# Second layer's additions on VectorE, bias products moved, combined rows transposed, a third output buffer

## The diff under test

- The second layer's dense terms (group 3) are added to `acc` by VectorE, not by GpSimd.
- The combined rows of a group are read by VectorE from the bank straight into `acc` (`add_moe`); ScalarE's copy to `tmp` and GpSimd's addition are gone.
- The bias product `b2f` times gates leaves the bank of the combined rows. It has one of its own (`b2_term`), two of the three just before the first tile and one five units later, and VectorE adds it (`add_b2`).
- A combined row block is turned by `pe.transpose` instead of a product with the identity that accumulates on the bias.
- `yo` has three buffers for two; `weigh` stands 1.5 units earlier; four constants share one semaphore (`bias`).

```diff
@@ -82,7 +82,7 @@
     "w16l": 3.4,
     "w16h": 1.7,
     "raw": 2.6,
-    "weigh": 6.5,
+    "weigh": 5.0,
     "moe": 2.2,
 }
 LAG = 3
...
@@ -463,18 +466,19 @@
         M0 = [4.0 * max(s for s in range(NS0) if STEPS[s][2] == g) + 10 for g in range(NG)]
         MO = UD + 4.0
         WP = [MO + AT["weigh"] + 1.7 * i for i in range(TA)]
+        BP = [US - 0.46, US - 0.44, US + 5.1]
         for g in range(NG):
             terms.append((M0[g] + after("x2a", g), "x2", g))
         for g in range(GA):
-            terms.append((WP[4 * g + 3] + AT["moe"] + 0.2, "moe", g))
+            terms.append((WP[4 * g + 3] + AT["moe"] + 0.8, "moe", g))
         terms.sort(key=lambda x: x[0])
         where = {(k, v): i for i, (_, k, v) in enumerate(terms)}
         ys = [i for i, (_, k, _) in enumerate(terms) if k == "y"]
 
         def in_tmp(i):
 
-            gated = terms[i][1] == "y"
-            return (s_tmp if gated else s_tma), sum((k == "y") == gated for _, k, _ in terms[:i + 1])
+            mine = terms[i][1]
+            return (s_tmp if mine == "y" else s_tma), sum(k == mine for _, k, _ in terms[:i + 1])
 
         gslot = {ti: j for j, ti in enumerate(ys)}
 
...
@@ -521,7 +525,8 @@
         for i in range(NTL):
             misc.append((tpos(i), ("t", i), (t_xl, i + 1)))
         for g in range(GA):
-            misc.append((WP[4 * g] + AT["moe"], ("moe", g), in_tmp(where[("moe", g)])))
+            misc.append((WP[4 * g] + AT["moe"], ("moe", g), (s_acc, where[("moe", g)] + 1)))
+            misc.append((BP[g], ("b2", g), (s_ab, g + 1)))
         misc.sort(key=lambda x: x[0])
         HOLD = {"xa": 4.5, "moe": 7.5, "bis": 1.8, "rk": 2.0}
         mb, held = {}, [(-1e9, None), (-1e9 + 1, None)]
...
@@ -756,13 +761,8 @@
             def fn(act):
                 if i >= NTMP:
                     act.wait_ge(s_acc, i - NTMP + 1)
-                if kind == "moe":
-                    act.wait_ge(t_moe, 4 * v + 4)
-                    src = bank[mb[("moe", v)][0]]
-                else:
-                    act.wait_ge(m_x2T, v + 1)
-                    src = bank[mb[("x2T", v)][0]]
-                act.activation(tmp[:, i % NTMP, :], src[:, :], ACT.Copy).then_inc(s_tma, 1)
+                act.wait_ge(m_x2T, v + 1)
+                act.activation(tmp[:, i % NTMP, :], bank[mb[("x2T", v)][0]][:, :], ACT.Copy).then_inc(s_tma, 1)
             return fn
 
         def add(i, kind, v):
...
@@ -778,12 +778,37 @@
                 eng.tensor_tensor(a, a, tmp[:, i % NTMP, :], ALU.add).then_inc(s_acc, 1)
             return fn
 
+        def add_moe(i, g):
+
+            def fn(dve):
+                dve.wait_ge(t_moe, 4 * g + 4)
+                dve.wait_ge(s_ab, g + 1)
+                dve.wait_ge(s_acc, i)
+                a = acc[:, g * 512:g * 512 + 512]
+                dve.tensor_tensor(a, a, bank[mb[("moe", g)][0]][:, :], ALU.add).then_inc(s_acc, 1)
+            return fn
+
+        def add_b2(g):
+
+            def fn(dve):
+                dve.wait_ge(t_b2, g + 1)
+                dve.wait_ge(s_acc, max(done0[g], where[("x2", g)] + 1))
+                a = acc[:, g * 512:g * 512 + 512]
+                dve.tensor_tensor(a, a, bank[mb[("b2", g)][0]][:, :], ALU.add).then_inc(s_ab, 1)
+            return fn
+
+        for g in range(GA):
+            at("dve", BP[g] + 0.02, add_b2(g))
+
         for i, (pos, kind, v) in enumerate(terms):
             if kind == "y":
                 at("dve", pos, gated(i, v))
+            elif kind == "x2":
+                at("act", pos + AT["copied"], copied(i, kind, v))
             else:
-                at("act", pos + AT["copied"], copied(i, kind, v))
-            if i + 1 in done0.values():
+                at("dve", pos + 0.05, add_moe(i, v))
+                continue
+            if i + 1 in done0.values() or (kind == "y" and v >= NS0):
                 at("dve", pos + 0.05, add(i, kind, v))
             else:
                 at("pool", pos + AT["add"], add(i, kind, v))
...
@@ -1823,16 +1848,16 @@
                 eng.tensor_copy(xt[:, i % NX, :], o[:, 0:2 * TS]).then_inc(t_xl, 1)
 
             def dve_y(dve):
-                if i >= 2:
-                    dve.wait_ge(t_ys[i % 2], 16 * (i // 2))
+                if i >= NY:
+                    dve.wait_ge(t_ys[i % NY], 16 * (i // NY))
                 dve.wait_ge(s_m2, US + 2 * i + 2)
-                dve.tensor_scalar(yo[:, i % 2, :], bank[4 + res_of[("tile", i)] % 2][:, 0:2 * D], 1.0 / (WS * HS), None,
+                dve.tensor_scalar(yo[:, i % NY, :], bank[4 + res_of[("tile", i)] % 2][:, 0:2 * D], 1.0 / (WS * HS), None,
                                   ALU.mult).then_inc(t_yo, 1)
 
             def sp_out(sp):
                 sp.wait_ge(t_yo, i + 1)
                 sp.dma_start(scy[i * TS:i * TS + TS, :].rearrange("(z p) d -> p z d", p=128),
-                             yo[:, i % 2, :].rearrange("p (z d) -> p z d", z=2)).then_inc(t_ys[i % 2], 16)
+                             yo[:, i % NY, :].rearrange("p (z d) -> p z d", z=2)).then_inc(t_ys[i % NY], 16)
 
             at("sp", p - 1 if i < NX else tpos(i - NX) + 0.5, sp_in)
             at("pe", mpos[("t", i)], pe_t)
...
@@ -1848,8 +1873,8 @@
 
             def fn(pool):
                 if n == 0:
-                    for z in range(2):
-                        pool.wait_ge(t_ys[z], 16 * ((NTL + 1 - z) // 2))
+                    for z in range(NY):
+                        pool.wait_ge(t_ys[z], 16 * ((NTL + NY - 1 - z) // NY))
                     pool.wait_ge(t_pl, 1)
                     pool.wait_ge(s_m2, US)
                 pool.indirect_dma_start(yg[:, n, :], None, scy, bass.IndirectOffsetOnAxis(idx2[:, k, i:i + 1], 0))\
...
@@ -1873,19 +1898,22 @@
             g = i // 4
 
             def fn(pe):
-                if i % 4 == 0:
-                    o = misc_bank(pe, ("moe", g))
-                    pe.wait_ge(s_gtb[g], 16)
-                    pe.wait_ge(ld["b2f1"], 16)
-                else:
-                    o = bank[mb[("moe", g)][0]]
-                if i % 4 == 0:
-                    pe.matmul(o[:, :], b2f[:, :], gTb[:, g * 512:g * 512 + 512], start=True, stop=False,
-                              skip_group_check=True)
-                o = o[:, (i % 4) * 128:(i % 4) * 128 + 128]
+                o = misc_bank(pe, ("moe", g)) if i % 4 == 0 else bank[mb[("moe", g)][0]]
                 pe.wait_ge(t_mo, i + 1)
-                pe.matmul(o, mo[:, i % 2, :], ident[:, :], start=False, stop=(i % 4 == 3), skip_group_check=True).then_inc(t_moe, 1)
-            return fn
+                pe.transpose(o[:, (i % 4) * 128:(i % 4) * 128 + 128], mo[:, i % 2, :], ident[:, :]).then_inc(t_moe, 1)
+            return fn
+
+        def b2_term(g):
+            def fn(pe):
+                o = misc_bank(pe, ("b2", g))
+                pe.wait_ge(s_gtb[g], 16)
+                if g == 0:
+                    pe.wait_ge(ld["bias"], 64)
+                pe.matmul(o[:, :], b2f[:, :], gTb[:, g * 512:g * 512 + 512], start=True, stop=True).then_inc(t_b2, 1)
+            return fn
+
+        for g in range(GA):
+            at("pe", mpos[("b2", g)], b2_term(g))
 
         for i in range(TA):
             at("pool", MO + 1.6 * i, gather(i, 0))
...
```

More of the change, by code:

```diff
@@ L93 @@
 NX = 3
+NY = 3
 MID = {
@@ L254, in build_adaln_ffn @@
         xt = sb("xt", [128, NX, 2 * TS], F16)
-        yo = sb("yo", [128, 2, 2 * D])
+        yo = sb("yo", [128, NY, 2 * D])
         mo1 = sb("mo1", [128, 2, D])
@@ L332, in build_adaln_ffn @@
         t_yo = sem("t_yo")
-        t_ys = [sem(f"t_ys{i}") for i in range(2)]
+        t_ys = [sem(f"t_ys{i}") for i in range(NY)]
         t_yg = [sem(f"t_yg{i}") for i in range(TA)]
@@ L337, in build_adaln_ffn @@
         t_moe = sem("t_moe")
+        t_b2 = sem("t_b2")
+        s_ab = sem("s_ab")
         s_raw = [sem(f"s_raw{i}") for i in range(2)]
@@ L992, in build_adaln_ffn @@
         at("act", -101, act_loads)
-        for name in ("b2T0", "b2T1", "b2f1", "b1f1", "gw1", "fgr", "iota8", "sort", "lang"):
+        for name in ("bias", "gw1", "fgr", "iota8", "sort", "lang"):
             load_sem(name)
@@ L998, in sp_consts @@
             for i in range(2):
-                sp.dma_start(b2T[i][:, :], t[f"b2T_{i}"]).then_inc(ld[f"b2T{i}"], 16)
-            sp.dma_start(b2f[:, :], t["b2_1"]).then_inc(ld["b2f1"], 16)
-            sp.dma_start(b1f[1][:, :], t["b1_1"]).then_inc(ld["b1f1"], 16)
+                sp.dma_start(b2T[i][:, :], t[f"b2T_{i}"]).then_inc(ld["bias"], 16)
+            sp.dma_start(b2f[:, :], t["b2_1"]).then_inc(ld["bias"], 16)
+            sp.dma_start(b1f[1][:, :], t["b1_1"]).then_inc(ld["bias"], 16)
             sp.dma_start(gw1[:, :], t["gw1"]).then_inc(ld["gw1"], 16)
@@ L1785, in dve_b2 @@
         def dve_b2(dve):
+            dve.wait_ge(ld["bias"], 64)
             for i in range(2):
-                dve.wait_ge(ld[f"b2T{i}"], 16)
                 last = dve.tensor_scalar(b2T[i][:, :], b2T[i][:, :], WS * HS, None, ALU.mult)
@@ L1914, in act_b1 @@
```

(2 more changed lines are left out.)

## The program it belongs to

```python
def _L0_ffn_ref(x, gate_weight, w1, b1, w2, b2):      # layer 1 of 2: "dense", gates by threshold
    logits = jnp.einsum('bld,ed->ble', x, gate_weight)
    kth_val = jnp.sort(logits.reshape(-1))[expert_k - 1]
    gates = logits * (logits >= kth_val)
    h = jax.nn.gelu(jnp.einsum('bld,ehd->bleh', x, w1) + b1, approximate=True)
    y = jnp.einsum('bleh,edh->blde', h, w2) + b2.T[None, None]
    return jnp.einsum('blde,ble->bld', y, gates)

def _L1_ffn_ref(x, gate_w, w1, b1, w2, b2, gamma, beta):   # layer 2: top 2 of 8 experts
    xn = layernorm(x) * gamma + beta
    w, idx = jax.lax.top_k(softmax(xn @ gate_w), 2)
    cw = sum_k(w / sum(w) * one_hot(idx, 8))
    h = jax.nn.gelu(jnp.einsum('bld,edh->eblh', xn, w1) + b1[:, None, None, :], approximate=False)
    out_e = jnp.einsum('eblh,ehd->ebld', h, w2) + b2[:, None, None, :]
    return jnp.einsum('ble,ebld->bld', cw, out_e) + x

x = x + _L0_ffn_ref(_L0_cond_ref(x, ...), ...)
x = x + _L1_ffn_ref(_L1_cond_ref(x, ...), ...)
```

## The kernel as it stood

| what | value |
|---|---|
| time, median of 3 runs (lowest, highest) | 378.47 us (377.31, 385.25) |
| the profiled execution: span | 377.3 us |
| PE busy | 345.8 us (92%) |
| DVE busy | 267.7 us (71%) |
| ACT busy | 239.5 us (63%) |
| POOL busy | 200.8 us (53%) |

### Profiler output for the unedited kernel

The page is one execution under the profiler, slowest core; times in us unless marked ns, Lnnn a source line. Parts: engine busy times, 40 slices in busy tenths (PEclk is TensorE's granted clock), DMA queues, the critical chain, the costliest instruction groups (busy, mean ns, idle before and its releaser), DMA issues.

```text
span 377.3 us, 7373 instructions
## 1 busy us (share of the span) xinstructions
PE 345.8 (92%) x2130; PEld 202.0 (54%) x2131; DVE 267.7 (71%) x780; ACT 239.5 (63%) x423; POOL 200.8 (53%) x185
## 2 busy tenths in 40 slices
PE   8998999999999999789679888959999999999982
PEld 6676654444444454345345343437998997444430
DVE  0457738877739999889988849617699985356761
ACT  1456478778777666576566645709678888656550
POOL 5699999200007766446857846810216300478874
PEclk9999999999999999999999989979999999999999
DMA  7859932620056565334435100121334324631211
GB/s 206 263 127 356 406 112 68 164 65 0 3 140 141 147 125 124 82 88 104 114 93 139 59 0 17 46 83 30 95 105 128 101 60 99 160 84 43 64 55 56
DMA packets 47456, 41.07 MB, mean 109 GB/s; under 512 B 6850, under 2 KB 41522, under 8 KB 47290
## 3 DMA queue, kind: packets, MB, share of 16 engines
q1 hardware_dynamic: 44632, 36.25, 34.5%
q0 software_dynamic: 1760, 3.71, 3.3%
q10 hardware_dynamic: 1026, 0.65, 0.6%
HBM read 28.93 MB, written 11.67 MB: 108 GB/s over the span
## 4 chain that ended last, share of the span: by engine, by line
PE 45%; POOL 20%; DVE 11%; issue 10%; DMA 7%; ACT 2%; SPq 1%; POOLq 1%; ACTq 1%; DVEq 0%
PE bank L651 9%; POOL sorted_in L1767 7%; POOL whl L1855 6%; POOL acc L778 5%; PE bank L600 4%; PE bank L602 4%; PE bank L601 4%; DMA sorted_out<-yo 2%; DVE l L710 2%; PE bank L663 2%; PE bank L662 2%; PE bank L664 2%; PE bank L577 2%; DMA mg<-in_maskt 2%; PE bank L579 2%
## 5 line engine op out<-in xcount | busy, mean ns | idle before, releaser
L686 ACT ACTIVATE h<-bank,b1f 128x512 f32<-128x512 f32 x160 | 105.0, 687 | 77.3 <-PE bank L651 65.3
L710 DVE SCALAR_TENSOR_TENSOR l<-h 128x512 f16<-128x512 f32 x118 | 89.2, 759 | 20.0 <-ACT h L698 18.1
L778 POOL TENSOR_TENSOR acc<-acc,tmp 128x512 f32<-128x512 f32 x43 | 61.8, 1438 | 64.2 <-DVE tmp L751 57.9
L651 PE MATMUL bank<-h,w 128*128 128x512 f32 x160 | 82.6, 598 | 0.0
L698 ACT ACTIVATE h<-h 128x512 f16<-128x512 f32 x108 | 67.8, 628 | 2.7
L600 PE MATMUL bank<-xh,whl 128*128 128x512 f16 x128 | 48.8, 381 | 0.0
L602 PE MATMUL bank<-xh,whl 128*128 128x512 f16 x128 | 48.7, 381 | 0.0
L601 PE MATMUL bank<-xl,whl 128*128 128x512 f16 x128 | 48.7, 381 | 0.0
L1855 POOL DMA_INDIRECT whl<-sorted_out,idx x24 | 24.8, 1035 | 31.5 <-DMA sorted_out<-yo 25.2
L680 ACT ACTIVATE h<-bank,b1f 128x256 f32<-128x256 f32 x76 | 31.4, 468 | 9.7 <-PE bank L579 6.7
L1767 POOL DMA_INDIRECT sorted_in<-xs,idx x24 | 28.9, 1202 | 15.0 <-DVE idx L1675 9.1
(11 more groups left out here) (222 smaller groups left out, 675.9 us busy)
## 6 DMA issues: line engine op xcount, KB each, us to landing
Gs<-gates SPq DMA_DIRECT2D x40, 256.0 KB, 5.0
wraw<-in_w SPq DMA_DIRECT2D x16, 512.0 KB, 3.8
sorted_in<-zer SPq DMA_DIRECT2D x14, 448.0 KB, 6.7
wraw<-sorted_in SPq DMA_DIRECT2D x19, 128.0 KB, 2.2
sorted_out<-yo SPq DMA_DIRECT2D x19, 128.0 KB, 1.9
first<-in_xtm SPq DMA_DIRECT2D x1, 1024.0 KB, 7.8
mg<-in_gbc SPq DMA_DIRECT2D x8, 128.0 KB
w<-in_w SPq DMA_DIRECT2D x8, 128.0 KB, 2.7
```

The source lines that it names most:

```text
L651: pe.matmul(o[:, :], w2[:, e, j * 128:j * 128 + 128], h32[:, u % NH, :], start=(c == 0), stop=(c == 3))\
L686: act.activation(h32[:, u % NH, :], bank[u % 4][:, :], ACT.Gelu if layer else ACT.Gelu_apprx_tanh, bias=b1f[layer][:, e * 4 + c:e * 4 + c ...
L710: dve.scalar_tensor_tensor(l16[:, slot(u), :], h32[:, u % NH, :], HS, h16[:, slot(u), :], ALU.mult, ALU.subtract).then_inc(s_lo, 1)
L778: eng.tensor_tensor(a, a, tmp[:, i % NTMP, :], ALU.add).then_inc(s_acc, 1)
```

## On the chip

Run time went down by 1.3%.

The changed kernel takes 373.9 us (median) beside 379.0 us for the kernel before. The ratio is 0.987, with a 95% interval of 0.984 to 0.991, so it is faster by 0.9 to 1.7%. The ratio leaves out slow executions, of which each kernel had one (1,999 us and 385.3 us), the medians do not (without its slow one the changed kernel's median is 373.0 us). Timed a second time, beside three of the experiments, it took 373.3 us (six executions) with a ratio of 0.985 (0.980 to 0.989).

What follows compares the result with a forecast made beforehand. From about 260 us on, TensorE was taken to set the time. Savings of 1.7 + 1.5 + 0.7 + 1.2, about 5.1 us off 378.5, gave 373.4 us, range 369.8 to 378.0.

Steps and rivals of the forecast that it cites:

- Relief of GpSimd counts 1.7 us: Dense stage: a third buffer and eleven additions fewer on GpSimd remove TensorE's 1.74 us stall for the last combined row: 1.7 us.
- The forecast's reason for the stall, late gathers: Dense stage: the last combined row came late because GpSimd's gathers share their queue with the additions; TensorE stands 1.74 us.
- The additions may move one kind at a time: Last 50 us: not stated; the sum adds separate terms of 1.7, 1.5, 0.7 and 1.2 us.
- The forecast's way to the other side: In-order VectorE waits for transposes and bias products, so low halves reach TensorE late; fourteen 0.7 us delays, 383 us; no separate chance.
- The transposes save half of each product: Combined rows: a transpose has one record, the float32 product two; half of 0.2 to 0.4 us per row goes, about 1.5 us.
- The bias products leave 2.5 us: Six records leave the dense stage, about 2.5 us of TensorE time, but reappear around the start of the tiles; 1.2 us credited.
- The last addition is 0.7 us shorter on VectorE: Kernel end: an addition of that size takes about 0.7 us on VectorE instead of some 1.4: 0.7 us gained.
- A third buffer starts the gathers 1 to 2 us earlier: Before the gathers: a third buffer starts them 1 to 2 us earlier, counted within the 1.7 us stall term.
- The earlier weighing was counted as nothing: Seven ScalarE and VectorE operations change places in slack and count nothing.

## Looking back

### Why the forecast time was right, and what in its reasons was not

The forecast was 373.4 us within 369.8 to 378.0, and the kernel took 373.9. The main cause of the gain is that TensorE's own work in the last dense steps became about 4.4 us shorter (three bias products of 1.05 us and 0.11 us for each of twelve rows), and that GpSimd, relieved of eleven additions, neither took this back in waits nor closed the kernel late: behind the last product 2.4 us fell away. Against it stand 1.3 us more in the tile stage. TensorE's part brought nothing without the relief of GpSimd: with TensorE's part alone (all additions left on GpSimd) the kernel took 382.2 us, and 380.9 with the weighing also put back, beside 379.2 before; with both parts it took 373.9. No run moved all additions and left TensorE's work as it was, so what the relief is worth by itself is not measured.

1. **Relief of GpSimd counts 1.7 us, the stall of TensorE that the profile shows. This step failed.** It read the wait of 1.74 us as all that GpSimd held back, and as something the relief would remove. The wait did not go: in the changed kernel's two profiles TensorE waits 0.9 and 1.8 us for combined rows. But when TensorE's work shrank and the additions stayed on GpSimd, these waits grew to 4.6 us (7.6 with the weighing as in the change), and nothing was gained. A wait shows only by how much the other path is longer than TensorE's at that moment. With the same weighing in both, the relief was worth 9.3 us (380.9 against 371.7) or 8.3 to 8.9 (382.2 against 373.9 and 373.3) on top of TensorE's part; in the profiles of the first pair the dense stage differs by 4.8 us, the end behind the last product by 2.5, where the forecast had 0.7, and the tile stage by 1.8, mostly because TensorE's granted clock stood at 0.5 for 6.0 us of it in the one and for 2.3 us in the other. The terms are not independent and cannot be summed from single removals. The forecast's reason for the stall, late gathers, is also at most a part of it. In the profile before, the last gather had landed when VectorE began on its row, and then the row's two instructions took 1.17 and 1.44 us while GpSimd was adding, against about 0.28 and 0.35 us elsewhere:

```profile
362.62 4.09 POOL L778 TENSOR_TENSOR acc<-acc,tmp 128x512 f32<-128x512 f32 x3
...
364.23 1.17 DVE L1865 TENSOR_SCALAR mo<-whl,wA 128x128 f32<-128x128 f32 x1 [1.85 <-DMA whl<-sorted_out,idx]
...
365.43 1.44 DVE L1868 SCALAR_TENSOR_TENSOR mo<-whl,wA,mo 128x128 f32<-128x128 f32 x1
```

   The excess, 2.0 us, is more than the 1.74 us that TensorE stood. This is an estimate from these rows; no run took it by itself.

2. **The additions may move one kind at a time.** The forecast did not say so, but its separate terms implied it. With only the dense terms moved to VectorE the kernel took 380.9 us, and with only the combined rows moved (in the changed kernel) 384.5. All additions follow one fixed order. Where it crosses engines, VectorE stood 6.2 and 6.0 us for an addition that GpSimd did between gathers, and TensorE's rows came late (single waits of 3.1 and 5.5 us). Behind each of these waits TensorE's granted clock was also 0.5 for 3.3 us. The forecast's way to the other side, VectorE blocked in order, is a real mechanism, but it was put on waits for TensorE. There it did not show; it shows on waits for GpSimd.

3. **The transposes save half of each product, about 1.5 us. Right.** The next product starts 0.22 us after a float32 product with the identity and 0.11 us after a transpose, so 12 blocks give 1.3 us. Timed, the kernel with products took 374.7 us, too near to the changed kernel to tell apart. The Trainium skill asks in "Perfetto Trace Analysis", section Transposes, that a transpose be used instead of a standard matmul for this; the trace agrees, with these numbers.

4. **The bias products leave 2.5 us and come back as 1.3, which credits 1.2. Right in kind, but too small.** Three products of 1.05 us left the dense stage, 3.15 us. Two of them now run while TensorE waits for the first tile's rows (3.66 us idle before, 1.63 after), and the third costs the tile stage 1.1 to 1.2 us, so about 2 us are gained. With all three put back the kernel took 376.9 us, 3.1 to 3.6 us more; this placement also made TensorE wait 2.6 us for a bank and spared it its 0.9 to 1.8 us of waits for combined rows. The forecast gave the credit to slack beside ScalarE in the tile stage; the gap in front of the stage is where it was.

5. **The last addition is 0.7 us shorter on VectorE. Right, but a term of about 1.8 us was missing, the forecast's largest omission.** From the last dense product to the end of the last addition the time fell from 2.7 to 2.0 us. From there to the end of the span it fell from 4.6 to 2.9 us, because GpSimd was no longer the last engine to work. A memset of 0.1 us on GpSimd behind the last addition brought the 4.6 us back, and the kernel took 375.5 us.

6. **A third buffer starts the gathers 1 to 2 us earlier. Not seen.** With two buffers the kernel took 374.2 us, 0.3 to 0.8 us more, which the noise does not tell from nothing, and the gathers started 4.9 us after the last tile product began, against 4.3 and 5.1 with three. GpSimd's first gather waits for the last store to land, in both.

7. **The earlier weighing was counted as nothing.** With it undone the kernel took 371.7 us beside 373.3, though the intervals overlap. With the earlier weighing VectorE waits 7.0 and 7.6 us for gathers in the dense stage and TensorE 0.9 and 1.8 us for combined rows; with the later it is 2.7 us and nothing. The dense stage is 0.6 and 1.7 us shorter with the later weighing. The tile stage of that profile is shorter as well, by 1.3 and 1.6 us; its shorter time at half clock explains that (2.3 us against 5.0 and 5.5), and the weighing does not.

So it was partly luck that the sum came out. Of 6.1 us between the profiles, the stall gave at most 0.8 instead of 1.7, the transposes 1.3 instead of 1.5, the bias products about 2 instead of 1.2, the last addition 0.7 as forecast, and 1.7 us at the end were in no term, while the tiles began 0.6 us later. What stays open is how the remaining microsecond or two splits between them: the timings of single parts differ by about as much as their intervals are wide.

### What to carry to other kernels

Before taking work off one engine, ask which other queue ends within a few microseconds of it: the 1.74 us wait here stood for two nearly equal paths, and work taken from one brought nothing while the other stayed as it was. Keep a chain of updates with a fixed order on one engine, or move all of it; here single additions left in GpSimd's busy queue held up VectorE, and through it TensorE, for 3 to 6 us. When a row comes late, look at whether its data or the instruction on it was slow. Place small independent products in a gap in which TensorE waits for data, and look at which engine works last.

### What the runs showed of the hardware

- The end of an execution depends on which engine works last. With GpSimd last, the span went on for 4.6 us after its last instruction (372.7 to 377.3 us before the change, 369.6 to 374.2 with the added memset, 375.6 to 380.2 with all additions on GpSimd). With VectorE last and GpSimd long idle it went on for 2.9 us (368.3 to 371.2). With VectorE last by 1.5 us (375.4 against 373.9 us) it ended at 378.6, 4.7 us after GpSimd and 3.2 after VectorE.
- In the changed kernel TensorE's granted clock fell from 1.0 to 0.5, that is from 2.4 to 1.2 GHz, at 250.0 us in one profile and 248.7 in the other, after TensorE had waited 1.63 and 0.57 us (first profile) for the first tiles' rows, and came back at 256.8 and 255.5 us. 48 dummy products kept it at 1.0 and made the tile stage 2.2 to 2.5 us shorter (67.7 us against 69.9 and 70.2). Two bias products in the same gap, 2 us of work, did not prevent the fall. In fourteen profiles that time at the low clock lasts 0 to 6.0 us behind the first tile product; less half of it, the stage takes 66.2 us in the three with the bias products late and 67.3 to 67.7 in the eleven with them early.
- A stall in the dense stage did the same: behind waits of 5.5 and 3.1 us the granted clock was 0.5 for 3.3 us, and a product of 512 columns took 0.63 us instead of 0.38.
- GpSimd's additions also lengthen VectorE's instructions. Before the change, twelve instructions that form the combined rows took 0.35 us each at the least and 1.93 us at the most, and the long ones lie over an addition on GpSimd:

```profile
341.21 1.90 DVE L1868 SCALAR_TENSOR_TENSOR mo<-whl,wA,mo 128x128 f32<-128x128 f32 x1
```

```profile
341.66 1.29 POOL L778 TENSOR_TENSOR acc<-acc,tmp 128x512 f32<-128x512 f32 x1
```

After the change the longest of the twelve took 0.39 us. The Trainium skill says in "SBUF — State Buffer", section "SBUF: two separate sides", that VectorE and GpSimd share a pair of ports that one instruction holds to its end, when VectorE has two inputs in SBUF and GpSimd reads SBUF. The trace agrees in that the VectorE instruction ends just behind GpSimd's addition (343.11 and 342.95 us). It does not show why it lost, for it is recorded as starting 0.45 us before that addition. No run here took this cost by itself.
